# Rounding of context and tokens on VectorE and ScalarE, bias addition of GpSimd behind the layer norm

### What does this kernel compute?

```python
x = x + attention(layernorm(x), memory, Wq, Wk, Wv, Wo, ...)

def fp8_quant_dequant(a):
    scale = 448.0 / max(amax(abs(a)), 1e-12)      # amax over the whole tensor
    return (clip(a * scale, -448, 448)).astype(float8_e4m3fn).astype(float32) / scale

x = x + fp8_quant_dequant(layernorm(x)) @ fp8_quant_dequant(ctx) + bias
x = x + feed_forward(layernorm(x))
```

### Which lines change?

The grid constant is no longer made by a VectorE pass (maximum, times 1.5 x 2^20) but by a ScalarE Relu pass with that factor as scale and a negative bias; the missing constant is put back in the two passes that use the grid. GpSimd's grid addition becomes a VectorE scalar_tensor_tensor, and so does the subtraction. The order of VectorE's work in a tensor is now mask(0), then for each chunk mask(c+1), add(c), subtract(c). In `cross`, GpSimd adds the bias to a residual tile as soon as that tile has been normalised, with the partition maximum between its tiles 11 and 12. The context's last subtraction now stands ahead of the four last output additions of `attend`.

```diff
@@ prepare, GpSimd
+            pool.memset(res["low"][:, :], -GRID * FP8_MIN).then_inc(ident_ready, 1)
@@ constants
+GRID = 1.5 * 2.0 ** 20
@@ class Rounding
...
     def find_power(self, vec, c):
...
         vec.tensor_scalar(g.bitcast(U32), part.bitcast(U32), EXPONENT, None, ALU.bitwise_and).then_inc(self.power, 1)
-        vec.wait_ge(self.power, 2 * c + 1)
-        vec.tensor_scalar(g, g, FP8_MIN, 1.5 * 2.0 ** 20, ALU.max, ALU.mult).then_inc(self.power, 1)
-
-    def add(self, pool, c):
-        pool.wait_ge(self.power, 2 * c + 2)
+
+    def lift(self, act, c):
+        act.wait_ge(self.power, c + 1)
+        g = self.grid[:, c % 2, :]
+        self.nc.scalar.activation(g, g, ACT.Relu, scale=GRID, bias=self.low[:, 0:1]).then_inc(self.lifted, 1)
+
+    def add(self, vec, c):
+        vec.wait_ge(self.lifted, c + 1)
         part = self.flat(self.src, c)
-        pool.tensor_tensor(part, part, self.grid[:, c % 2, :], ALU.add).then_inc(self.shifted, 1)
+        vec.scalar_tensor_tensor(part, self.grid[:, c % 2, :], GRID * FP8_MIN, part, ALU.add, ALU.add)\
+            .then_inc(self.shifted, 1)
 
     def take_away(self, vec, c):
         vec.wait_ge(self.shifted, c + 1)
-        vec.tensor_tensor(self.flat(self.dst, c), self.flat(self.src, c), self.grid[:, c % 2, :], ALU.subtract)\
-            .then_inc(self.rounded, 1)
+        vec.scalar_tensor_tensor(self.flat(self.dst, c), self.grid[:, c % 2, :], GRID * FP8_MIN,
+                                 self.flat(self.src, c), ALU.add, ALU.subtract).then_inc(self.rounded, 1)
+
+    def scale_and_lift(self, act):
+        self.scale(act, 0)
+        for c in range(1, NCH):
+            self.scale(act, c)
+            self.lift(act, c - 1)
+        self.lift(act, NCH - 1)
+
+    def round_off(self, vec, between=lambda c: None):
+        self.find_power(vec, 0)
+        for c in range(NCH):
+            if c + 1 < NCH:
+                self.find_power(vec, c + 1)
+            between(c)
+            self.add(vec, c)
+            self.take_away(vec, c)
@@ attend, GpSimd and ScalarE
             context.share_max(pool)
-            for c in range(NCH):
-                context.add(pool, c)
...
-            for c in range(NCH):
-                context.scale(act, c)
+            context.scale_and_lift(act)
@@ attend, VectorE
-            for c in range(3):
-                context.find_power(vec, c)
-                if c:
-                    context.take_away(vec, c - 1)
-            context.take_away(vec, 2)
-            context.find_power(vec, 3)
+            context.round_off(vec)
             vec.wait_ge(x_in, 16 * QUARTERS)
...
-            context.take_away(vec, 3)
@@ cross, GpSimd
-            tokens.share_max(pool)
-            for c in range(NCH):
-                tokens.add(pool, c)
-
             pool.wait_ge(bias_in, 16)
             for t in range(TT):
+                if t == 3 * TT // 4:
+                    tokens.share_max(pool)
+                pool.wait_ge(normed, t + 1)
                 pool.tensor_tensor(x2[:, t, :], x2[:, t, :], bias[:, t // QT, :], ALU.add).then_inc(biased, 1)
@@ cross, ScalarE
-            for c in range(NCH):
-                tokens.scale(act, c)
+            tokens.scale_and_lift(act)
@@ cross, VectorE
             for t in range(TT):
-                last = vec.tensor_scalar(y[:, t, :], x2[:, t, :], mv[:, t, 0:1], rows[:, 3, t:t + 1],
-                                         ALU.subtract, ALU.mult)
-            last.then_inc(normed, 1)
-            vec.wait_ge(normed, 1)
+                vec.tensor_scalar(y[:, t, :], x2[:, t, :], mv[:, t, 0:1], rows[:, 3, t:t + 1],
+                                  ALU.subtract, ALU.mult).then_inc(normed, 1)
+            vec.wait_ge(normed, TT)
...
-            for c in range(NCH):
-                tokens.find_power(vec, c)
-                if c:
-                    tokens.take_away(vec, c - 1)
-            tokens.take_away(vec, NCH - 1)
+            tokens.round_off(vec)
```

More of the change, by code:

```diff
@@ L429, with __init__ @@
 class Rounding:
-    def __init__(self, nc, sem, name, src, dst, grid, amax):
-        self.nc, self.src, self.dst, self.grid, self.amax = nc, src, dst, grid, amax
+    def __init__(self, nc, sem, name, src, dst, grid, amax, low):
+        self.nc, self.src, self.dst, self.grid, self.amax, self.low = nc, src, dst, grid, amax, low
+        self.lifted = sem(name + "_lifted")
         self.own_max, self.all_max = sem(name + "_own_max"), sem(name + "_all_max")
@@ L547, in attend @@
         context = Rounding(nc, sem, "ctx", res["context"], room(kT, BF16, TT, D), room(wqT, F32, 2, CH * D),
-                           res["amax"][:, 0, :])
+                           res["amax"][:, 0, :], res["low"])
         EARLY_OPS, LATE_OPS = 12, 10
@@ L1114, in cross @@
         yT = room(res["wqT"], BF16, DC, TOK)
-        tokens = Rounding(nc, sem, "tok", y, y_q, room(res["woT"], F32, 2, CH * D), res["amax"][:, 1, :])
+        tokens = Rounding(nc, sem, "tok", y, y_q, room(res["woT"], F32, 2, CH * D), res["amax"][:, 1, :], res["low"])
         bias = room(res["xi"][:, 0:4], F32, B, D)
@@ L1665, in decoder_layer @@
             ("amax", [P, 2, 4]),
+            ("low", [P, 1]),
             ("xi", [P, H, QN]),
```

### What does the profiler show before the change?

One profiled execution on the slowest core, in us unless ns is written; L12 is line 12 of the kernel. 1 busy time (PEld: TensorE's weight loads), 2 busy tenths in 40 slices (PEclk: granted clock), 3 DMA queues, 4 the chain that ended last, 5 costly groups with the idle time before them and its releaser, 6 DMA issues. The chain is left out here.

```text
span 1839.0 us, 25882 instructions
## 1 busy us (share of the span) xinstructions
PE 1438.4 (78%) x4964; PEld 693.5 (38%) x4984; DVE 1584.4 (86%) x4695; ACT 1284.0 (70%) x2801; POOL 1184.9 (64%) x2154
## 2 busy tenths in 40 slices
PE   6776878998899899899989979988776032218998
PEld 3522433444344355344445434433333021103443
DVE  5666898999999999899999999998845878999887
ACT  1226888998888899889889988888862121345665
POOL 0045888999898899889889989988844171020000
PEclk9888999999999999999999999998889565557999
DMA  6201000000000000000100000010021203000001
GB/s 240 115 0 45 2 1 1 1 1 24 2 1 25 24 2 24 1 1 1 49 1 1 1 1 2 1 47 1 1 92 69 91 0 101 25 0 0 29 25 38
DMA packets 20967, 49.99 MB, mean 27 GB/s; under 512 B 3777, under 2 KB 6337, under 8 KB 18369
## 3 DMA queue, kind: packets, MB, share of 16 engines
q1 hardware_dynamic: 16576, 45.62, 6.7%
q10 hardware_dynamic: 4224, 2.66, 0.5%
HBM read 36.72 MB, written 11.53 MB: 26 GB/s over the span
## 5 line engine op out<-in xcount | busy, mean ns | idle before, releaser
L625 POOL TENSOR_SCALAR a_pooled<-X,a_tau 128x512 f32<-128x512 f32 x768 | 518.0, 689 | 0.0
L1013 DVE BATCH_NORM_STATS2 a_state<-a_pooled 128x6 f32<-128x512 f32 x768 | 503.8, 686 | 1.5 <-POOL a_pooled L625 1.5
L723 PE MATMUL a_score_ps<-kT,xi 128*128 128x512 f32 x768 | 414.8, 657 | 78.0 <-DVE X L1004 42.9
L734 PE MATMUL a_value_ps<-a_wT,v 128*128 128x512 f32 x768 | 351.6, 601 | 0.0
L1004 DVE TENSOR_SCALAR_CACHE_REDUCE X<-a_score_ps 128x512 f32<-128x512 f32 x384 | 260.3, 678 | 97.8 <-PE a_score_ps L723 94.5
L666 PE MATMUL a_turn_ps<-a_ident,X 128*128 128x128 f32 x1536 | 254.9, 294 | 83.6 <-POOL X L646 58.7
L810 ACT ACTIVATE a_wT<-a_turn_ps 128x1024 f32<-128x1024 f32 x192 | 195.2, 1017 | 154.5 <-PE a_turn_ps L666 148.3
L787 ACT ACTIVATE a_summed<-X,a_ntau 128x512 f32<-128x512 f32 x384 | 273.5, 712 | 10.2 <-DVE a_ntau L933 7.0
L666 PEld LDWEIGHTS a_turn_ps<-a_ident,X 128*128 128x128 f32 x1536 | 181.8, 148 | 246.9 <-issue 139.1
L642 POOL TENSOR_SCALAR X<-X,a_ntau 128x512 f32<-128x512 f32 x384 | 259.5, 693 | 8.5
L1009 DVE BATCH_NORM_STATS2 a_state<-a_clipped 128x6 f32<-128x512 f32 x384 | 258.0, 677 | 8.0 <-ACT a_clipped L780 8.0
(11 more groups left out here) (197 smaller groups left out, 1864.5 us busy)
## 6 DMA issues: line engine op xcount, KB each, us to landing
raw<-in_L_ffn_W_dram SPq DMA_DIRECT2D x8, 1024.0 KB, 4.9
X<-in_x_dram SPq DMA_DIRECT2D x4, 1024.0 KB, 18.6
scratch_zT<-p_zT SPq DMA_DIRECT2D x4, 1024.0 KB, 4.4
a_zq<-scratch_zT SPq DMA_DIRECT2D x4, 1024.0 KB, 4.9
a_x<-in_x_dram SPq DMA_DIRECT2D x4, 1024.0 KB, 5.3
X<-in_ctx_dram SPq DMA_DIRECT2D x1, 4096.0 KB, 13.7
out_dram<-f_result SPq DMA_DIRECT2D x16, 256.0 KB, 2.0
scratch_x<-a_x SPq DMA_DIRECT2D x3, 1024.0 KB, 4.8
```

The lines of the kernel that those rows point to most:

```text
L625: pool.tensor_scalar(pooled[:, (n + t) % POOL_RING, :], X[:, (g - j) % H, t, :], HUGE, tau[:, g % 2, j - 1, t:t + 1], ALU.min, ALU.max).th ...
L723: pe.matmul(score_ps[:, t % 2, :], xi[:, c, t * P:(t + 1) * P], kT[:, c, :], start=True, stop=True).then_inc(scores_done, 1)
L734: last = pe.matmul(value_ps[:, 0, :], v[:, n, c * HD:(c + 1) * HD], wT[:, n, :], start=n == 0, stop=n == NC - 1)
L1013: vec.bn_stats(early_stats[:, (j - 1) * QT + t, :], pooled[:, (before("pool", g) + k) % POOL_RING, :])\
```

### What were the times without the change?

| | us |
|---|---|
| median of three runs | 1844.89 (1843.51 to 1846.73) |
| the profiled execution, its own time | 1840.88 |
| its span in the profile | 1839.0 |
| PE busy | 1438.4 (78%) |
| DVE (VectorE) busy | 1584.4 (86%) |
| ACT (ScalarE) busy | 1284.0 (70%) |
| POOL (GpSimd) busy | 1184.9 (64%) |

### What did the forecast say?

VectorE's in-order stream was taken to set the end, waiting for GpSimd's grid add in every chunk, both engines excluding each other on SBUF pairs. Terms -11.8 - 12.2 - 2 + 14 + 3 = -9 us gave 1836 us, range 1826 to 1842.

### What happened to the run time?

The edit saved 1.0% of the run time.

| | before | after |
|---|---|---|
| median, us | 1845.81 (4 runs) | 1827.17 (4 runs) |
| ratio after/before | | 0.9897 (95% interval 0.9877 to 0.9917) |
| the profiled execution, its own time, us | 1840.88 | 1828.49 |
| its span, us | 1839.0 | 1826.6 |
| DVE busy, us | 1584.4 | 1593.8 |

The kernel is 18.6 us (1.0%) faster by the medians; the interval of the ratio is 15 to 23 us. VectorE's busy time rose while the kernel got faster: what went away was its waiting for GpSimd.

A forecast was written before the change was run, and what follows sets the result against it.

The forecast's parts named there:

- Context rounding, forecast -11.8: Context stage, first scaling to last subtraction: 41.5 us shrinks at about 6.0 a chunk plus 3 for the start, saving 11.8 us.
- Token rounding, forecast -12.2: Tokens, first scaling to first final addition: 39.5 us becomes about 27.3, saving 12.2.
- Bias additions beside the normalisation: the engines take turns, forecast +14: Token normalisation (7.39 us): twelve GpSimd bias additions stretch VectorE's passes by about 1.2 each, giving back 14 us.
- The last four bias additions on the one-column scale operations, forecast +3: Tokens: the last four bias additions fall on the one-column scale operations, giving back 3 us more.
- Sixteen final additions, forecast -2: Final additions: they follow TensorE's products instead of GpSimd's 1.27 a tile, saving 2 us.
- Outside these stages, forecast 0: Rest of the kernel: the prediction's sum has no term for it.
- The forecast's alternative: Token normalisation: VectorE keeps the memory until its sixteen passes are through; 8 us less given back, about 1828 us.

### Why was the prediction right in direction and range, and where its sum failed?

The prediction was 1836 us (1826 to 1842) against 1827.17 measured: faster, inside the range near its low end, with a forecast gain of 9 us where 18.6 came.

The main cause of the outcome is the context rounding, where GpSimd's grid additions left VectorE's path and nothing was given back: that stage went from 41.8 to 29.3 us, and with this half alone the kernel took 1831.62 us against 1846.70. With the token half alone it took 1843.98 against 1846.42: the same replacement is made there, but the bias additions of GpSimd, moved beside VectorE's normalisation, hand nearly all of it back.

- **Context rounding, forecast -11.8: right, -12.6.** The forecast took 2.34 us for a pass of three operands over 128x2048; it is 2.29, the same as a plain subtraction. Making the grid constant on VectorE again, with GpSimd still out of the roundings (1837.87 us), left the context stage at 32.8 us, so 9.0 of the 12.6 us come from GpSimd's leaving (with the new order of VectorE's passes) and 3.5 from ScalarE's pass. The forecast read the kernel before as waiting for GpSimd in every chunk. It waits in three of the context's four, for 7.29, 4.38 and 2.23 us; behind the subtraction stretched to 6.58 us the second chunk needed no wait.
- **Token rounding, forecast -12.2: right without the contention.** From the first scaling to the first final addition the stretch shrank by 9.1 us; with the 3.9 us that the last four bias additions put on its passes taken off, it is 13.0.
- **Bias additions beside the normalisation: the engines take turns, forecast +14: right mechanism, too large.** The normalisation grew by 11.3 us. The forecast charged each of twelve additions with nearly its whole duration, about 1.2 us. A normalisation tile rose from 0.535 us to at most 1.485, and 11.3 us over twelve additions is 0.94 us a turn; the rest of an addition overlaps. The forecast's own row had this already: in the feed stage of the kernel before a pass of 0.74 us rose to at most 4.99, so by 4.25 us, beside GpSimd additions of 4.76 (two in 9.52 us). With the additions back behind the rounding the normalisation took 7.39 us again and the kernel 1819.35. The Trainium skill, "SBUF — State Buffer", section "Who interferes with whom", says that a VectorE pass with two SBUF inputs contends with a GpSimd instruction that reads SBUF, that in a two-port mode, which tensor_scalar can enter, whoever issues first holds the shared pair of ports for its whole instruction, and that a tensor_reduce never contends. The runs agree: the two kinds of pass were stretched, and beside the same additions, held back until the normalisation was over, the maximum reduction stayed at 8.69 us.
- **The last four bias additions on the one-column scale operations, forecast +3: wrong place, size close.** GpSimd's first addition after the partition maximum started 6.73 us after it, when the one-column operations were long over; the four additions fell on the token passes instead, 3.9 us.
- **Sixteen final additions, forecast -2: the step that failed most, -5.0.** The forecast saw that they would follow TensorE instead of GpSimd's 1.27 a tile, but put 2 us on it with no working. TensorE had been busy since 1494.46 at a granted clock of 0.53 (near the 1.2 GHz level) and was at 1.00 (2.4 GHz) when the additions began at 1500.46; sixteen tiles took 14.2 us, of which VectorE's own passes are 12. In the run with the grid constant on VectorE, where TensorE had been idle for 8 us and its clock was 0.57 as the additions began, they took 16.5 us.
- **Outside these stages, forecast 0.** The four stretches account for 15.4 of the 18.6 us. The interval of the gain starts at 15 us, which leaves room for noise; but with the context rounding alone the medians also gave some 3 us more than the rows (15.1 against 12.6), and with the token half alone they did not (2.4 against 2.8). Where these 3 us lie stays open. That the measured time fell inside the range owes something to its width: the sum missed half of the gain.

The forecast's alternative, that VectorE keeps the memory until its sixteen passes are through (about 1828 us), did not happen, though its time is the closer one; that is chance. GpSimd's first addition started at 1442.23, 0.7 us after the first of the sixteen passes had begun, and the tiles were stretched one by one, the median one to 1.48 us.

### What carries over to other kernels?

An engine that is idle by its busy share is no free place for work if it takes turns at the memory with the engine that sets the end: here sixteen additions of 1.25 us on GpSimd cost VectorE 15.2 us (11.3 on the normalisation, 3.9 on the token passes) and brought back 6.2 (5.0 on the final additions, 1.2 of waiting ahead of them). Before moving such work, look for what stands beside it: a reduction took it without a loss, tensor_scalar and two-input passes paid about 0.94 us an addition. And when a partition maximum shares that engine's queue, let it not stand right behind ordinary work: with twelve bias additions begun beside the reduction, VectorE waited 12.46 us for the maximum, 5.92 of them in GpSimd's gap, against 0.49 us with the additions moved behind it. Work right behind the maximum starts late as well, so keep there what nobody waits for.

### What did the hardware show that was not expected?

- GpSimd stands idle for 5.5 us or more between ordinary work and a partition maximum, in both directions, with no instruction and no semaphore in the profile. Ahead of it: 5.51 us for the context's maximum in the kernel before, 5.52 in the changed one, and 5.92 for the tokens' with the bias additions beside the reduction. In the changed kernel the gap ahead of the tokens' maximum was hidden in a 10.05 us wait for the reduction. Behind it: 6.73 us in the changed kernel and 10.45 in the context stage of the kernel before, where VectorE waited for the addition behind it; so part of what the change saves in that stage is this gap. The Trainium skill, "GPSIMD Engine Reference", section "2.1 Instruction dispatch", tells of about 6 us for loading code at the first call of a freshly loaded kernel, with nothing visible in a profile. The length agrees with the gap ahead, which here came at both maxima of one execution; that loading is the cause was not tested.
- Delaying work may have helped by accident: in the changed kernel, with products started later, TensorE ran without a break into the final additions, and these were 2.3 us shorter than in the kernel with the grid constant on VectorE, where it had stood idle for 8 us. No run changed this alone.
